# Low parts of the FFN weights on VectorE, one-hot scaling by partition on ScalarE, GpSimd without work in the choosing stage

## The chip, the cores and the metric

One core of one Trainium2 chip. The metric is the device time of one execution in microseconds (us). Before the change the median of 3 runs is 645.91 us (645.58 to 646.16).

## The reference

Input x is one image of 256 channels and 96 x 96 pixels; a pixel is a token, 9216 in all. The layer has two parts:

```python
x = x + conv(_ln_c(x), Wq, bq, Wk, bk, Wv, bv)   # a 1x1 convolution, gated by a frequency filter's result
t = tokens(x)
t = t + ffn(_ln_t(t), mask, wr, br, w1, b1, w2, b2)
# ffn: weights = x @ wr + br
#      idx = the 4607 tokens of largest weight (k - 1, with k = half of 9216)
#      y = (gelu(x[idx] @ w1 + b1) @ w2 + b2) * weights[idx]
#      result = x, with y added at the rows idx
```

In the kernel's launch 9216 tokens of 256 numbers go in and come out; the FFN has 1024 hidden units.

## The kernel before, in words

The kernel is written engine by engine: each engine has its own list of instructions, in the order in which they stand, and semaphores join the lists. VectorE is `dve`, ScalarE `act`, GpSimd `pool`, TensorE `pe`, SyncE (plain DMAs) `sp`. A `wait_ge` holds every later instruction of its engine.

Stages 1 to 3 (to about 327 us) normalise the tokens, compute the value convolution and the gate, write the result of the first part as a table of tokens to memory, write the output of the tokens that are not routed, and leave a weight for every token in `w_all`, 128 partitions x 72 tiles.

Stage 4, the choosing stage, finds the 4607 largest weights. Eleven rounds on VectorE (lines 1040 to 1048) find the threshold three bits at a time: compare with eight candidates, count, let TensorE add the counts over the partitions (L1346), pick a candidate. Each round needs the one before. Then every chosen token gets a slot number. Its high part gives a one-hot of 36 for each of 72 tiles (`oh_hi`, L1079, 128 x 2592 bfloat16), its low part one of 128 (`oh_lo`, L1084, 72 instructions). `oh_id` holds `oh_hi` twice: the first 36 columns of each tile are multiplied by the tile's number (GpSimd, L503), the second 36 by the partition's number (VectorE, L1082). 72 matmuls of `oh_lo` by `oh_id` (L1354, in groups of 12 as the one-hots come) give the list of token numbers, `idx`. L1096 completes it and L1184 copies its first part to `idx_get`.

Beside the rounds the weights of the FFN arrive (SP, L438 and L439). All matmuls of the FFN are made of three products of a high and a low part. ScalarE rounds w1 and w2 to their high parts (L662, L663), GpSimd subtracts these from the weights for the low parts (L488, two instructions, semaphore `w_parts`).

Stage 5 is the FFN: 9 chunks of 512 tokens, numbered (f, b) with f and b from 0 to 2. For each, GpSimd gathers 4 times 128 rows by indirect DMA (L493) and later scatters the results (L499); the gathers of the first three chunks are issued one behind the other. VectorE normalises the rows (`rows_in`, L1112), ScalarE rounds them (`high`, L682), VectorE takes the low part (`low`, L1117), TensorE transposes both (L1366), VectorE and ScalarE copy the results (`channels`, L1134, and `channels_low`, L687). `hidden` (L1381) is 8 groups of 6 matmuls, each group followed by a gelu on ScalarE (L674) into one of 4 buffers and a split into high and low part on VectorE (`splits`, L1141 and L1143), which frees the buffer. `second` (L1395) multiplies by w2. `unrouted` (L1124, L1128) prepares what the result is added to.

Before the loop of stage 5 the first chunk and part of the second are worked in an order written by hand: on VectorE rows_in(0, 0), low, channels, then rows_in(0, 1), low(0, 1), unrouted(0, 0), six of the eight splits, channels(0, 1). TensorE waits for both low weights ahead of hidden(0, 0).

Of the kernel before, what the change touches and what calls it, by code (L numbers as in the profile page):

```python
# [36 lines left out]
TILES = THIRDS * COLS  # L37
# [6 lines left out]
FT = (KEEP + P - 1) // P  # L44
# [53 lines left out]
def layer_kernel(nc, x, wq, wv, bq, bv, wr, wr_c, b2, br, w1, b1, w2, const_f, const_i, const_b, fwd_basis,  # L98
                 inv_basis, out):
    f32, bf16, i32, i16 = mybir.dt.float32, mybir.dt.bfloat16, mybir.dt.int32, mybir.dt.int16  # L100
    u32, f32r = mybir.dt.uint32, mybir.dt.float32r
    ALU = mybir.AluOpType
    ACT = mybir.ActivationFunctionType
# [11 lines left out]
    with ctx:  # L115
# [3 lines left out]
        def sem(name):  # L119
            return ctx.enter_context(nc.semaphore(name))  # L120
# [43 lines left out]
        w1_hi, w1_lo = (sb(f"w1_{x}", [P, HALVES, HID], f32r) for x in ("hi", "lo"))  # L164
        w2_hi, w2_lo = (sb(f"w2_{x}", [P, HT, C], f32r) for x in ("hi", "lo"))
        raw = ExitStack()
        w1_raw = sb("w1_raw", [P, HALVES, HID], until=raw)
        w2_raw = sb("w2_raw", [P, HT, C], until=raw)
# [15 lines left out]
        def const(name):  # L184
            return cf[:, CF[name][0]:CF[name][1]]

        def constb(name):
            return cb[:, CB[name][0]:CB[name][1]]
# [3 lines left out]
        def by_tile(v):  # L192
            return v.rearrange("p (t a) -> p t a", a=1).broadcast_to([P, TILES, FT])
# [64 lines left out]
        oh_hi = words(6500, TILES, FT, dt=bf16).rearrange("p (t s) -> p t s", s=FT)  # L258
# [61 lines left out]
        s4_cnt = sem("s4_cnt")  # L320
        s4_tot = sem("s4_tot")
        s4_hi = sem("s4_hi")
        s4_oht = sem("s4_oht")
        s4_hot = sem("s4_hot")
        s4_ids = sem("s4_ids")
        s4_idx = sem("s4_idx")
# [116 lines left out]
        def _(pool):  # L443
# [39 lines left out]
            gate_add(STEPS - 1, 1)  # L483


            pool.wait_ge(w_hi, 2)
            for raw_w, hi, lo in ((w1_raw, w1_hi, w1_lo), (w2_raw, w2_hi, w2_lo)):
                pool.tensor_tensor(lo[:, :, :], raw_w[:, :, :], hi[:, :, :].bitcast(f32), ALU.subtract).then_inc(w_parts, 1)  # L488


            def gather(b, arrived=None):
                for j in range(TPC):
                    pool.indirect_dma_start(got[b][:, j, :], None, table[:, :],  # L493
# [2 lines left out]
            def scatter(b, short=False, js=range(TPC)):  # L496
                for j in js:
                    n = KEEP - P * (FT - 1) if short and j == TPC - 1 else P
                    pool.indirect_dma_start(out[:, :], bass.IndirectOffsetOnAxis(idx_put[0:n, b, j:j + 1].bitcast(u32), 0),  # L499
                                            res[0:n, j, :], None).then_inc(scat[b], 16)  # L500

            pool.wait_ge(s4_hi, 1)
            pool.tensor_tensor(oh_id[:, :, 0:FT], oh_hi, by_tile(constb("iota")[:, 0:TILES]), ALU.mult).then_inc(s4_oht, 1)  # L503

            pool.wait_ge(table_out, 16 * NCHUNK)
            pool.wait_ge(base_out, 16 * NCHUNK)
# [23 lines left out]
        def _(act):  # L530
# [158 lines left out]
            def stage5(f, b, one=True, two=True):  # L689
# [3 lines left out]
                if two:  # L693
                    high(*earlier(f, b, -2))
                    channels_low(*earlier(f, b, -2))

            act.wait_ge(s4_idx, 1)
            high(0, 0)
            channels_low(0, 0)
# [13 lines left out]
        def _(dve):  # L713
# [365 lines left out]
            dve.tensor_tensor(oh_hi, constb("iota")[:, 0:FT].rearrange("p (a s) -> p a s", a=1).broadcast_to([P, TILES, FT]), by_tile(hi_b),  # L1079
                              ALU.is_equal).then_inc(s4_hi, 1)  # L1080
            dve.wait_ge(s4_hi, 1)
            dve.tensor_scalar(oh_id[:, :, FT:2 * FT], oh_hi, const("part"), None, ALU.mult)  # L1082
            for t in range(TILES):
                ins = dve.tensor_scalar(oh_lo[:, t, :], constb("iota"), lo_f[:, t:t + 1], None, ALU.is_equal)  # L1084
                if t % TPS == TPS - 1:
# [13 lines left out]
            def rows_in(f, b):  # L1099

                c = THIRDS * f + b
                first = isinstance(c, int) and c == 0
                if b > 0:
                    dve.wait_ge(got_in[b], 16 * TPC * (f + 1))
                elif not first:
                    dve.wait_ge(got_in[b], 16 * TPC * f)
                if not isinstance(c, int) or c >= 1:
                    dve.wait_ge(s5_tr, 2 * c)
                for j in range(TPC):
                    if first:  # L1110
                        dve.wait_ge(tile_in[j], 16)
                    ins = dve.tensor_scalar(ln_tok[:, j, :], got[b][:, j, 0:C], got[b][:, j, C:C + 1], got[b][:, j, C + 1:C + 2], ALU.mult, ALU.add)  # L1112
                ins.then_inc(s5_ln, 1)

            def low(f, b):
                dve.wait_ge(s5_lnhi, THIRDS * f + b + 1)
                dve.tensor_tensor(lnt_lo[:, :, :], ln_tok[:, :, :], lnt_hi[:, :, :].bitcast(f32), ALU.subtract).then_inc(s5_lnlo, 1)  # L1117

            def unrouted(f, b):

                c = THIRDS * f + b
                dve.wait_ge(s5_ln, THIRDS * f + b + 1)
                for j in range(TPC):
                    ins = dve.tensor_scalar(got[b][:, j, 0:C], got[b][:, j, 0:C], got[b][:, j, C + 2:C + 3], got[b][:, j, C + 1:C + 2], ALU.mult, ALU.add)  # L1124
                ins.then_inc(s5_unr, 1)
                dve.wait_ge(s5_unr, c + 1)
                for j in range(TPC):
                    ins = dve.scalar_tensor_tensor(got[b][:, j, 0:C], b2_s[:, :], got[b][:, j, C + 3:C + 4], got[b][:, j, 0:C], ALU.mult, ALU.add)  # L1128
                ins.then_inc(s5_base, 1)
# [53 lines left out]
            dve.wait_ge(base_out, 16 * NCHUNK)  # L1183
            dve.tensor_copy(idx_get[:, :, :].rearrange("p b j -> p (b j)"), idx[:, 0:TPS]).then_inc(s5_idx, 1)  # L1184
            dve.tensor_copy(ident_r[:, :], ident).then_inc(ident_in, 1)
            rows_in(0, 0)
            low(0, 0)
            channels(0, 0)
            rows_in(0, 1)
            low(0, 1)  # L1190
            unrouted(0, 0)
            splits(0, 0, range(0, 6))
            channels(0, 1)
# [12 lines left out]
        def _(pe):  # L1206
# [135 lines left out]
            for i in range(n_rounds + 3):  # L1342
# [4 lines left out]
                if prefixes:  # L1347
                    ins = pe.matmul(ps[:, 0, 4:8], constb("tri"), cnt_b[:, 0:4], start=True, stop=True)
                ins.then_inc(s4_tot, 1)
            pe.wait_ge(s4_oht, 1)  # L1350
            for t in range(TILES):
                if t % TPS == 0:
                    pe.wait_ge(s4_hot, t // TPS + 1)
# [51 lines left out]

            pe.wait_ge(ident_in, 1)
            transpose5(0, 0)
            pe.wait_ge(w_parts, 2)
            hidden(0, 0)
            transpose5(0, 1)  # L1410
            for b in range(THIRDS):
                stage5(0, b)
            with pe.Fori(1, FSTEPS - 1) as f:
# [110 lines left out]
```

## Time and profile before

| what | value |
|---|---|
| median of 3 runs | 645.91 us |
| profiled execution | 646.24 us |
| its span, first to last instruction | 644.4 us |
| TensorE busy, matmuls | 467.0 us (72%) |
| VectorE busy | 490.3 us (76%) |
| ScalarE busy | 263.4 us (41%) |
| GpSimd busy | 214.3 us (33%) |
| mean granted clock of TensorE | 0.862 of full speed |

All rows of the trace below are of the profiled execution, in microseconds from the start of its span. PE is TensorE's matmuls, PEld its loads of weights, DVE VectorE, ACT ScalarE, POOL GpSimd, SP SyncE. A row of the timeline gives start, length, engine, line, operation, output<-input, shapes, the number of instructions merged in it, and in brackets the time that the engine idled before it with what the profile takes to have ended that. Starts on one engine can lie a little ahead of the end before, as instructions overlap. A granted clock of 1.00 is 2.4 GHz, 0.50 is 1.2 GHz.

### The profile page before, as it was taken

The page shows a single profiled execution, that of the slowest core. Times are in us where ns is not written, and L with a number is a line of the kernel's source. Part 1 is how long each engine was busy: PE and PEld are TensorE (multiplying, and loading weights), DVE is VectorE, ACT ScalarE, POOL GpSimd, SP SyncE. Part 2 cuts the span into 40 slices and gives each one's busy share as a digit, 9 for nine tenths or more (in the row PEclk, how much of TensorE's full clock was granted, in tenths as well). Part 3 has the DMA queues.
Part 4 walks back from the last instruction along what each step waited for, and adds up shares of the span by engine and source line. Part 5 has one row for each costly group of instructions (what it writes and reads, how often), then busy time and mean ns, then how long its engine had stood idle before and what let it go on. Part 6 is the DMA issues. An engine that isn't in the chain of part 4 may idle for free.

```text
span 644.4 us, 8208 instructions
## 1 busy us (share of the span) xinstructions
PE 467.0 (72%) x2612; PEld 365.6 (57%) x2612; DVE 490.3 (76%) x1075; ACT 263.4 (41%) x413; POOL 214.3 (33%) x146
## 2 busy tenths in 40 slices
PE   0899988859998677873000011899999999999970
PEld 0688876625554344442000011779989989989970
DVE  6799975962789999999988894796866867866410
ACT  2689986904433455544353000442332332332200
POOL 1022322001397373655501323301451451351040
PEclk9999998987998778879555555799999999999995
DMA  9999887033233456435494001200110120110010
GB/s 284 302 268 146 120 128 110 1 91 106 58 101 102 168 173 220 164 134 179 183 387 141 1 0 44 59 1 4 64 59 18 59 59 18 59 59 25 17 58 9
DMA packets 36646, 67.27 MB, mean 104 GB/s; under 512 B 4099, under 2 KB 24710, under 8 KB 36486
## 3 DMA queue, kind: packets, MB, share of 16 engines
q1 hardware_dynamic: 23174, 47.48, 21.6%
q0 software_dynamic: 13440, 19.38, 15.1%
q8 instruction: 18, 0.29, 0.2%
q14 instruction: 14, 0.11, 0.1%
HBM read 33.15 MB, written 23.92 MB: 89 GB/s over the span
## 4 chain that ended last, share of the span: by engine, by line
PE 51%; DVE 29%; issue 7%; DMA 4%; ACT 3%; POOL 1%; SPq 1%; DVEq 1%; ACTq 0%; POOLq 0%
PE ps L1381 16%; PE ps L1395 16%; PE ps L1242 8%; DMA rows<-in_x 4%; PE ps L1216 4%; DVE stats L919 3%; DVE qmax L895 2%; DVE mixed L943 2%; PE ps L1366 2%; DVE arena L1084 2%; ACT vabs L593 2%; PE ps L1229 2%; DVE small L737 2%; DVE arena L1040 1%; DVE arena L1043 1%
## 5 line engine op out<-in xcount | busy, mean ns | idle before, releaser
L1216 PE MATMUL ps<-wq_s,arena 128*128 128x256 f32 x288 | 86.0, 449 | 17.9 <-ACT arena L618 17.9
L674 ACT ACTIVATE act_out<-ps,b_s 128x512 f32<-128x512 f32 x72 | 49.6, 689 | 90.4 <-PE ps L1381 90.4
L1216 PEld LDWEIGHTS ps<-wq_s,arena 128*128 128x128 f32 x288 | 60.0, 221 | 37.6 <-ACT arena L618 22.0
L1395 PE MATMUL ps<-w_hi,hid_hi 128*128 128x256 f32 x288 | 81.3, 282 | 0.0
L1395 PE MATMUL ps<-w_hi,hid_lo 128*128 128x256 f32 x288 | 80.7, 280 | 0.0
L1395 PE MATMUL ps<-w_lo,hid_hi 128*128 128x256 f32 x288 | 80.7, 280 | 0.0
L493 POOL DMA_INDIRECT got<-token_table,idx_get x36 | 37.3, 1037 | 129.5 <-DVE res L1163 104.5
L1242 PE MATMUL ps<-wv_s,vabs 128*128 128x265 f32 x288 | 69.1, 395 | 0.0
L1242 PEld LDWEIGHTS ps<-wv_s,vabs 128*128 128x128 f32 x288 | 54.8, 195 | 9.4
L1381 PE MATMUL ps<-ln_hi,w_hi 128*128 128x512 f32 x144 | 58.1, 403 | 2.4 <-ACT ln_lo L687 1.2
L464 POOL TENSOR_TENSOR rows<-rows,gate 128x1024 f32 (+1 forms) x17 | 46.1, 2715 | 40.3 <-DVE gate L907 40.3
L1381 PE MATMUL ps<-ln_lo,w_hi 128*128 128x512 f32 x144 | 57.9, 402 | 0.0
L1381 PE MATMUL ps<-ln_hi,w_lo 128*128 128x512 f32 x144 | 57.7, 401 | 0.0
L1395 PEld LDWEIGHTS ps<-w_lo,hid_hi 128*128 128x128 f32 x288 | 54.5, 189 | 0.4
L499 POOL DMA_INDIRECT out_tokens<-res,idx_put x36 | 40.0, 1112 | 44.0 <-DVE idx_put L1149 17.2
L1395 PEld LDWEIGHTS ps<-w_hi,hid_hi 128*128 128x128 f32 x288 | 54.5, 189 | 0.4
L1395 PEld LDWEIGHTS ps<-w_hi,hid_lo 128*128 128x128 f32 x288 | 54.5, 189 | 0.0
L1346 PE MATMUL ps<-arena,cb 128*128 128x8 bf16 (+2 forms) x14 | 2.6, 188 | 69.1 <-DVE arena L1043 35.4
L1143 DVE TENSOR_TENSOR hid_lo<-act_out,hid_hi 128x512 fp32r<-128x512 f32 x72 | 49.8, 692 | 2.5
L791 DVE TENSOR_REDUCE ext<-vabs (+1 forms) x36 | 42.0, 1212 | 8.2 <-ACT vabs L553 7.4
L454 POOL DMA_DIRECT2D rows<-bv_s x18 | 23.3, 1296 | 72.0 <-ACT rows L558 72.0
L1141 DVE CAST hid_hi<-act_out 128x512 fp32r<-128x512 f32 x72 | 30.7, 426 | 20.4 <-ACT act_out L674 20.4
(181 smaller groups left out, 958.0 us busy)
## 6 DMA issues: line engine op xcount, KB each, us to landing
rows<-bv_s POOLq DMA_DIRECT2D x18, 530.0 KB, 5.5
token_table<-rows SPq DMA_DIRECT2D x18, 530.0 KB, 4.0
rows<-in_x SPq DMA_DIRECT2D x18, 512.0 KB, 5.2
arena<-in_x SPq DMA_DIRECT2D x18, 512.0 KB, 4.1
out_tokens<-vabs SPq DMA_DIRECT2D x18, 512.0 KB, 5.3
arena<-in_inv_basis SPq DMA_DIRECT2D x18, 256.0 KB, 3.3
w_raw<-in_w SPq DMA_DIRECT2D x2, 1024.0 KB, 6.3
arena<-in_fwd_basis SPq DMA_DIRECT2D x1, 1242.0 KB, 11.5
```

What stands on the lines that cost most here:

```text
L454: pool.dma_start(r, by_channel(bv_s[:, :], TPC, ROW), accum_op=ALU.add).then_inc(s1_biased, 16)
L464: pool.tensor_tensor(r, r, gate_of_third(b), ALU.mult).then_inc(s3_gated, 1)
L493: pool.indirect_dma_start(got[b][:, j, :], None, table[:, :], bass.IndirectOffsetOnAxis(idx_get[:, b, j:j + 1].bitcast(u32), 0)).then_inc( ...
L499: pool.indirect_dma_start(out[:, :], bass.IndirectOffsetOnAxis(idx_put[0:n, b, j:j + 1].bitcast(u32), 0), res[0:n, j, :], None).then_inc(s ...
L674: act.activation(act_out[:, t % 4, :], ps[:, 2 + t % 2, :], ACT.Gelu_apprx_tanh, bias=b1_s[:, t:t + 1]).then_inc(s5_gelu, 1)
L791: ins = dve.tensor_reduce(ext[:, i, bass.ds(c, 1), :].rearrange("p c h -> p (c h)"), v, AX.X, op, apply_absolute_value=True)
L1141: dve.tensor_copy(hid_hi[b][:, t, :], act_out[:, t % 4, :]).then_inc(s5_hi, 1)
L1143: dve.tensor_tensor(hid_lo[b][:, t, :], act_out[:, t % 4, :], hid_hi[b][:, t, :].bitcast(f32), ALU.subtract).then_inc(s5_split, 1)
L1216: ins = pe.matmul(o, lhs[:, h * CHUNK + j * P:h * CHUNK + (j + 1) * P], w[:, h, :], start=False, stop=j % 2 == 1 and h == HALVES - 1)
L1242: ins = pe.matmul(o, v[:, h * CHUNK + j * P:h * CHUNK + (j + 1) * P], wv_s[:, h, :], start=h == 0, stop=h == HALVES - 1)
L1381: ins = pe.matmul(o, w[:, h, ws], x[b][:, h, :], start=i == 0, stop=i == len(products) - 1)
L1395: ins = pe.matmul(o, x[b][:, t, js], w[:, t, :], start=t == 0 and x is hid_hi and w is w2_hi, stop=last)
```

## The change

GpSimd loses both of its pieces of work in the choosing stage. The subtractions for the low parts of w1 and w2 go to VectorE, into the hand-written order at the start of stage 5: w1's behind the copies of L1184 and L1185 and ahead of rows_in(0, 0), w2's between low(0, 1) and unrouted(0, 0). TensorE waits for w1's ahead of hidden(0, 0) and for w2's ahead of the first stage5. The product of `oh_hi` and the tile's number goes from GpSimd to VectorE, in the place of the product with the partition's number, and that goes to ScalarE as an activation with a scale per partition; TensorE waits for ScalarE's instead of GpSimd's.

```diff
--- before.py
+++ after.py
@@ -320,7 +320,7 @@
         s4_cnt = sem("s4_cnt")
         s4_tot = sem("s4_tot")
         s4_hi = sem("s4_hi")
-        s4_oht = sem("s4_oht")
+        s4_ohp = sem("s4_ohp")
         s4_hot = sem("s4_hot")
         s4_ids = sem("s4_ids")
         s4_idx = sem("s4_idx")
@@ -483,11 +483,6 @@
             gate_add(STEPS - 1, 1)
 
 
-            pool.wait_ge(w_hi, 2)
-            for raw_w, hi, lo in ((w1_raw, w1_hi, w1_lo), (w2_raw, w2_hi, w2_lo)):
-                pool.tensor_tensor(lo[:, :, :], raw_w[:, :, :], hi[:, :, :].bitcast(f32), ALU.subtract).then_inc(w_parts, 1)
-
-
             def gather(b, arrived=None):
                 for j in range(TPC):
                     pool.indirect_dma_start(got[b][:, j, :], None, table[:, :],
@@ -498,9 +493,6 @@
                     n = KEEP - P * (FT - 1) if short and j == TPC - 1 else P
                     pool.indirect_dma_start(out[:, :], bass.IndirectOffsetOnAxis(idx_put[0:n, b, j:j + 1].bitcast(u32), 0),
                                             res[0:n, j, :], None).then_inc(scat[b], 16)
-
-            pool.wait_ge(s4_hi, 1)
-            pool.tensor_tensor(oh_id[:, :, 0:FT], oh_hi, by_tile(constb("iota")[:, 0:TILES]), ALU.mult).then_inc(s4_oht, 1)
 
             pool.wait_ge(table_out, 16 * NCHUNK)
             pool.wait_ge(base_out, 16 * NCHUNK)
@@ -694,6 +686,8 @@
                     high(*earlier(f, b, -2))
                     channels_low(*earlier(f, b, -2))
 
+            act.wait_ge(s4_hi, 1)
+            act.activation(oh_id[:, :, FT:2 * FT], oh_hi, ACT.Copy, scale=const("part")).then_inc(s4_ohp, 1)
             act.wait_ge(s4_idx, 1)
             high(0, 0)
             channels_low(0, 0)
@@ -1079,7 +1073,7 @@
             dve.tensor_tensor(oh_hi, constb("iota")[:, 0:FT].rearrange("p (a s) -> p a s", a=1).broadcast_to([P, TILES, FT]), by_tile(hi_b),
                               ALU.is_equal).then_inc(s4_hi, 1)
             dve.wait_ge(s4_hi, 1)
-            dve.tensor_scalar(oh_id[:, :, FT:2 * FT], oh_hi, const("part"), None, ALU.mult)
+            dve.tensor_tensor(oh_id[:, :, 0:FT], oh_hi, by_tile(constb("iota")[:, 0:TILES]), ALU.mult)
             for t in range(TILES):
                 ins = dve.tensor_scalar(oh_lo[:, t, :], constb("iota"), lo_f[:, t:t + 1], None, ALU.is_equal)
                 if t % TPS == TPS - 1:
@@ -1183,11 +1177,18 @@
             dve.wait_ge(base_out, 16 * NCHUNK)
             dve.tensor_copy(idx_get[:, :, :].rearrange("p b j -> p (b j)"), idx[:, 0:TPS]).then_inc(s5_idx, 1)
             dve.tensor_copy(ident_r[:, :], ident).then_inc(ident_in, 1)
+
+            def weights_low(raw_w, hi, lo):
+                dve.wait_ge(w_hi, 2)
+                dve.tensor_tensor(lo[:, :, :], raw_w[:, :, :], hi[:, :, :].bitcast(f32), ALU.subtract).then_inc(w_parts, 1)
+
+            weights_low(w1_raw, w1_hi, w1_lo)
             rows_in(0, 0)
             low(0, 0)
             channels(0, 0)
             rows_in(0, 1)
             low(0, 1)
+            weights_low(w2_raw, w2_hi, w2_lo)
             unrouted(0, 0)
             splits(0, 0, range(0, 6))
             channels(0, 1)
@@ -1347,7 +1348,7 @@
                 if prefixes:
                     ins = pe.matmul(ps[:, 0, 4:8], constb("tri"), cnt_b[:, 0:4], start=True, stop=True)
                 ins.then_inc(s4_tot, 1)
-            pe.wait_ge(s4_oht, 1)
+            pe.wait_ge(s4_ohp, 1)
             for t in range(TILES):
                 if t % TPS == 0:
                     pe.wait_ge(s4_hot, t // TPS + 1)
@@ -1405,9 +1406,10 @@
 
             pe.wait_ge(ident_in, 1)
             transpose5(0, 0)
-            pe.wait_ge(w_parts, 2)
+            pe.wait_ge(w_parts, 1)
             hidden(0, 0)
             transpose5(0, 1)
+            pe.wait_ge(w_parts, 2)
             for b in range(THIRDS):
                 stage5(0, b)
             with pe.Fori(1, FSTEPS - 1) as f:
```

## Rows read from the trace of the kernel before

**Rows 1.** Chain of waits, in order of time: start, length, what.
```profile
407.23 13.65 PE ps L1381 x48
...
423.37 11.43 PE ps L1381 x48
...
602.07 22.72 PE ps L1395 x192
```
**Rows 2.** Timeline of the choosing stage, 349.78 to 360.5, VectorE and GpSimd.
```profile
349.78 0.17 DVE L1048 TENSOR_TENSOR arena<-arena,ci 128x8 int32<-128x8 int32 x1
...
351.35 8.94 POOL L488 TENSOR_TENSOR w_lo<-w_raw,w_hi 128x2048 fp32r<-128x2048 f32 x2 [36.79 <-ACT w_hi L663]
...
352.07 3.80 DVE L1045 TENSOR_TENSOR arena<-arena 128x8 int32<-128x8 int32 x1
...
356.10 4.22 DVE L1048 TENSOR_TENSOR arena<-arena,ci 128x8 int32<-128x8 int32 x1
```
**Rows 3.** Timeline of the one-hots, 371 to 392.
```profile
371.61 2.86 DVE L1079 TENSOR_TENSOR arena<-cb,arena 128x2592 bf16<-128x2592 bf16 x1
374.50 5.26 DVE L1082 TENSOR_SCALAR arena<-arena,cf 128x2592 bf16<-128x2592 bf16 x1
374.55 4.53 POOL L503 TENSOR_TENSOR arena<-arena,cb 128x2592 bf16<-128x2592 bf16 x1 [14.25 <-DVE arena L1079]
379.69 11.78 DVE L1084 TENSOR_SCALAR arena<-cb,arena 128x128 bf16<-128x128 bf16 x72
```
**Rows 4.** Groups by line of ScalarE: count | busy us, mean ns | idle before.
```profile
L662 ACT ACTIVATE w_hi<-w_raw 128x2048 fp32r<-128x2048 f32 x1 | 1.9, 1910 | 15.0 <-DMA w_raw<-in_w 15.0
```
**Rows 5.** Timeline of the first gathers; last, L493 from 395 to 412, min/median/max ns.
```profile
393.74 0.22 DVE L1185 CAST ident_r<-cf 128x128 fp32r<-128x128 f32 x1
395.16 1.09 POOL L493 DMA_INDIRECT got<-token_table,idx_get  x1 [16.09 <-issue]
...
398.12 0.41 DVE L1112 TENSOR_SCALAR ln_tok<-got 128x256 f32<-128x256 f32 x1 [4.16 <-DMA got<-token_table,idx_get]
...
403.48 1.23 DVE L1117 TENSOR_TENSOR lnt_lo<-ln_tok,lnt_hi 128x1024 fp32r<-128x1024 f32 x1 [1.18 <-ACT lnt_hi L682]
...
404.10 1.43 POOL L493 DMA_INDIRECT got<-token_table,idx_get  x1 [0.30 <-issue]
...
L493 POOL DMA_INDIRECT got<-token_table,idx_get x12: 942/947/1426, 395.2 to 409.6; - x12
```
**Rows 6.** Timeline from low(0, 1) to hidden(0, 1), 409.9 to 423.9.
```profile
409.92 1.23 DVE L1117 TENSOR_TENSOR lnt_lo<-ln_tok,lnt_hi 128x1024 fp32r<-128x1024 f32 x1 [1.12 <-ACT lnt_hi L682]
...
411.07 1.38 DVE L1124 TENSOR_SCALAR got<-got 128x256 f32<-128x256 f32 x4
...
414.52 0.69 DVE L1143 TENSOR_TENSOR hid_lo<-act_out,hid_hi 128x512 fp32r<-128x512 f32 x1
...
416.71 0.69 ACT L674 ACTIVATE act_out<-ps,b_s 128x512 f32<-128x512 f32 x1 [0.71 <-PE ps L1381]
...
421.35 0.86 PE L1366 MATMUL ps<-ident_r,lnt_lo 128*128 128x128 f32 x8
421.55 1.22 DVE L1134 CAST ln_hi<-ps 128x1024 fp32r<-128x1024 f32 x1 [1.01 <-PE ps L1366]
422.24 1.02 ACT L687 ACTIVATE ln_lo<-ps 128x1024 fp32r<-128x1024 f32 x1 [0.63 <-PE ps L1366]
...
423.37 0.46 PE L1381 MATMUL ps<-ln_hi,w_hi 128*128 128x512 f32 x1 [1.16 <-DVE ln_hi L1134]
```
**Rows 7.** Pauses of TensorE in stage 3; stretches of 1 us, busy, then PEclk, DMA.
```profile
225.78 1.44 PE L1216 MATMUL ps<-wq_s,arena 128*128 128x256 f32 x5 [1.54 <-ACT arena L618]
...
264.73 2.11 PE L1216 MATMUL ps<-wq_s,arena 128*128 128x256 f32 x5 [1.67 <-ACT arena L618]
...
265.00:266.00 1.00, 1.00 (x4) 0.69 (x4) 1.00 (x1) 1.00 (x2) 1.00 (x1) 0.67 1.05 127
...
268.00:269.00 1.00, 1.00 (x4) 0.48 (x4) 1.00 (x2) 0.00 (x0) 1.00 (x1) 0.62 1.05 422
```

## The prediction

> **What bounds the kernel now.** I read the chain of waits first, then the timeline of its choosing stage engine by engine, then the start of the FFN. From 423.37 on, the chain is TensorE alone, without a pause until the last 192 matmuls end near 624.8 [rows 1]. So whatever moves the start of hidden(0, 1) moves the end by as much; what happens on VectorE, ScalarE and GpSimd behind that point is covered. Ahead of it TensorE does little, and the chain is VectorE's rounds of choosing, the one-hots, the first gathers and the first rows.
>
> In the choosing stage two VectorE instructions stand out [rows 2]. L1045 and L1048 work on 128x8 numbers; L1048 took 0.17 us at 349.78, and L1045 has the same size. While GpSimd made the low weights (two instructions, 8.94 us from 351.35), L1045 took 3.80 and L1048 4.22. L1045 ends near 355.87, just behind the first GpSimd instruction (351.35 + 4.47), and L1048 at 360.32, just behind the second. VectorE was held, not busy. The same shows at the one-hot [rows 3]: L1082 starts at 374.50, GpSimd's L503 runs 374.55 to 379.08, and L1082 ends at 379.76, so only about 0.7 us of its 5.26 are work.
>
> **The change part by part.** Times are those of the profiled execution, 646.24 us around a span of 644.4; the median of the runs shown, 645.91, lies 0.33 lower.
>
> (a) The low weights leave GpSimd. L1045 and L1048 fall back to 0.17 each: 3.63 + 4.05 = **7.68 us gained**, all on the chain, since each round waits for the one before. Nothing else is late there: GpSimd has no other work in this stage, SP has already issued the weights, and ScalarE's high parts were ready when GpSimd started. No DMA is moved.
>
> (b) One-hot scaling. VectorE drops L1082 and takes the product by tile number that GpSimd had. From L1082's start to the next one's, 374.50 to 379.69, are 5.19 us [rows 3]. The new instruction has the size (128x2592 bf16) and kind of L1079, two SBUF operands of which one is broadcast along the row, so I price it like that: 2.86, less the 0.07 by which the next instruction starts ahead of an end (374.50 + 5.26 against 379.69), 2.79. **Gain 2.40 us.** Bounds: 0.7, the free part of L1082 (gain 4.5), and 4.53, GpSimd's own time for it (gain 0.7); I take L1079 as the nearest row.
>
> (c) ScalarE's scaling by the partition's number, also 128x2592. ScalarE took 1.91 for 128x2048 [rows 4]; in proportion 2.4. It starts with VectorE's new product. TensorE, which now waits for it, needs 12 one-hots too: 2.79 + 12 x 11.78/72 = 4.75 us after the same start [rows 3]. So 2.3 us of cover, and ScalarE had no work there: it costs nothing. Without that cover its 2.4 us would lie on the path.
>
> (d) Low parts of w1 on VectorE, ahead of rows_in(0, 0). Length: L1079 took 2.86 for 2592 elements and L1117 1.23 for 1024 [rows 3, 5], 1.04 ns each, so 2.29 for 2048. It starts where L1185 lets it, 393.74 + 0.14 = 393.88 [rows 5], and ends at 396.17. The first row arrives at 398.12, so VectorE itself loses nothing. But the gathers' issue on GpSimd starts at 395.16, inside it. A row shows what such an overlap did: the gather at 404.10 met L1117 (until 404.71) and took 1.43, where the median of the twelve is 0.947 [rows 5]; of 0.61 us overlap 0.48 were added. Here the overlap is 396.17 - 395.16 = 1.01, less the same 0.13: **0.89 us lost**, as the gathers follow back to back and the first rows wait for them. Bounds: 0, and 2.29 if even the start of the issue is pushed behind the instruction.
>
> The Trainium skill (SBUF — State Buffer, section SBUF: two separate sides) says that a VectorE instruction with two SBUF inputs contends for the shared ports only with a GpSimd instruction that reads SBUF. It leaves open whether an indirect DMA's issue is one. If it were none, the sum would be without the 0.89; the 1.43 speaks for the loss.
>
> (e) Low parts of w2, between low(0, 1) and unrouted(0, 0): 2.29 less an overlap of 0.08 with what follows (409.92 + 1.23 against 411.07) = 2.21 us more ahead of unrouted, six splits and channels(0, 1) on VectorE [rows 6]. Before, VectorE had finished the splits 1.01 us ahead of L1134, at 420.54. Now they end at 422.75 and L1134 at 423.97. TensorE's hidden(0, 1) waits for that and for ScalarE's L687, which ended at 423.26; its start at 423.37 follows L687, so L1134 (end 422.77) had slack. Is L687 late as well? The gelu at 416.71 reuses the buffer of the first split, whose second half now ends at 414.52 + 0.69 + 2.21 = 417.42, so that gelu starts 0.7 later; the last two groups of hidden(0, 0) and the transposes move by some 0.3, and L687 ends near 423.6, ahead of L1134. So **0.7 us lost** (423.97 - 423.26). Bounds: 0, and 2.21.
>
> (f) TensorE's own wait for both weights becomes a wait for w1 ahead of hidden(0, 0) and for w2 ahead of stage5; both are done by then (396.17, and about 413.4, on the axis of before). Nothing.
>
> Sum: -7.68 - 2.40 + 0.89 + 0.70 = **-8.49 us**; 646.24 becomes 637.75, the median **637.4**.
>
> **The rivals.** All are given against the median.
> - *TensorE's clock falls in the longer pause.* Between the transposes and hidden(0, 1) TensorE paused 1.16 [rows 6] and would pause about 1.55 (422.5 to 424.07). After a pause of 1.67, ended at 264.73, the clock fell from 2.4 to 1.2 GHz at 265.33 and came back at 268.62; after one of 1.54, ended at 225.78, it did not [rows 7]. 3.3 us at half the rate lose about 1.6, and nothing behind gives it back: **639.0**. For it: the new pause lies between these two. Against: it lies at the shorter one.
> - *The gathers are not held.* The first gather took 1.09 without any VectorE work beside it [rows 5], so lengths differ for other reasons too. Without the 0.89: **636.5**.
> - *Both moved subtractions cost in full.* 2.29 and 2.21 in place of 0.89 and 0.70: +2.9, **640.3**. Against: the overlap row added less than its overlap, and the 1.01 idle in front of L1134.
> - *The new product runs at the rate of the freed L1082*, 0.7 us: **635.3**. Against: L1079 at 2.86.
> - *The change does not do what it says:* the two rounds were long for a reason of VectorE's own, and stay so. Only (b) is gained: 645.91 - 2.40 + 1.59 = **645.1**, no change within what can be told. Against: both ends fall on the GpSimd instructions' ends.
> - *Slower:* TensorE's clock stays at 1.2 GHz from hidden(0, 0) on. It came up during that block before: its 48 matmuls took 13.65, the next 48 11.43 [rows 1]. If it stayed low through both, they would take about 22.9 each, 20.7 more: **658**. About half of a stretch at the low clock is lost, so it decides against the change only from some 17 us more at that clock. Against: VectorE and not TensorE now sets the end of hidden(0, 0), and the block is as dense as before.
>
> **How the numbers follow.** Forecast (637.4, own range 636.7 to 638.2) 0.52; clock falls 0.20; gathers free 0.10; both in full 0.08; fast product 0.05; stalls stay 0.03; slower 0.02. The range for 8 in 10 takes in the first three and their rounding, 636.0 to 639.9, and leaves out 0.18. Faster and slower mean by over 0.2% (1.29 us), about what a measurement of this kernel tells from no change: faster 0.95, same 0.03, slower 0.02.
>
> **What would show it.** (a) every L1045 and L1048 at 0.17 us, and the eleven rounds evenly 2.7 us apart. (b) the product 2.86 us, the first one-hot 2.79 behind its start. (c) ScalarE's instruction over 2 us ahead of TensorE's first one-hot matmul. (d) the first gather near 2.0 us long, the others near 0.95. (e) L1134 without idle time in front of it, hidden(0, 1) starting 0.1 behind L1134's end. A granted clock below 1.00 behind that start would be the first rival. Wrong would be a first gather of 1.1 us or under, a pause above 2 us ahead of hidden(0, 1), or any other wait of TensorE behind it.

## The result, and the profile after

The changed kernel takes 637.23 us (median of 4 runs, 636.73 to 637.75), the kernel before 645.75 (4 runs, 645.39 to 646.16) beside it: a ratio of 0.9866, with a 95% interval from 0.9854 to 0.9879. The profiled execution took 637.75 us with a span of 636.0, where before it was 646.24 and 644.4.

Lines of the changed kernel have other numbers: L1030 is L1024 now, L1045 and L1048 are L1039 and L1042, L1079 is L1073, L1084 is L1078, L1134 is L1128, L687 is L679, L1117 is L1111, L1381 is L1382, L493 is L488, L1112 is L1106, L1143 is L1137, L1184 is L1178, L1354 is L1355, L1366 is L1367, L674 is L666. New are L690 (ScalarE's scaling), L1076 (VectorE's product by the tile's number) and L1183 (VectorE's two subtractions). In the experiments the numbers shift again by a few lines; there the operation and the tile names tell which line is meant.

Four rows cut the span into pieces that can be compared: the first count of the choosing stage, the copy to idx_get, the start of hidden(0, 0), the start of hidden(0, 1). The first two in the timeline of the kernel before; the others of it stand in [rows 1]:

```profile
326.71 0.23 DVE L1030 TENSOR_SCALAR_CACHE_REDUCE arena<-w_all 128x72 f32<-128x72 f32 x1
...
393.66 0.17 DVE L1184 COPY idx_get<-idx 128x12 int32<-128x12 int32 x1
```

The same four in the timeline of the changed kernel:

```profile
327.12 0.23 DVE L1024 TENSOR_SCALAR_CACHE_REDUCE arena<-w_all 128x72 f32<-128x72 f32 x1
...
383.97 0.17 DVE L1178 COPY idx_get<-idx 128x12 int32<-128x12 int32 x1
...
398.49 0.77 PE L1382 MATMUL ps<-ln_hi,w_hi 128*128 128x512 f32 x1 [1.21 <-ACT ln_lo L679]
...
415.23 0.48 PE L1382 MATMUL ps<-ln_hi,w_hi 128*128 128x512 f32 x1 [1.35 <-DVE ln_hi L1128]
```

| stretch (difference of two starts, us) | before | after | moved by | forecast |
|---|---|---|---|---|
| to the first count | 326.71 | 327.12 | +0.41 | 0 |
| choosing: first count to idx_get | 66.95 | 56.85 | -10.10 | -10.08 |
| idx_get to hidden(0, 0) | 13.57 | 14.52 | +0.95 | +0.89 |
| hidden(0, 0) to hidden(0, 1) | 16.14 | 16.74 | +0.60 | +0.70 |
| hidden(0, 1) to the end of the span | 221.03 | 220.77 | -0.26 | 0 |
| span | 644.4 | 636.0 | -8.4 | -8.49 |

The first and the last stretch hold no line that the change touches; they move by some tenths from one execution to the next, also among the runs below. The first one lies between 325.86 and 327.55 us in their profiled executions, 1.7 us apart. So where kernels lie a microsecond or less apart, the stretches behind the first count say more than the medians.

In the choosing stage the held instructions [rows 2] are gone. Groups by line of VectorE, all rounds together (count | busy, mean ns of one | idle before):

```profile
L1039 DVE TENSOR_TENSOR arena<-arena 128x8 int32<-128x8 int32 x11 | 1.8, 167 | 0.4
L1042 DVE TENSOR_TENSOR arena<-arena,ci 128x8 int32<-128x8 int32 x10 | 1.7, 166 | 0.3
```

At the one-hots, where [rows 3] stood, the timeline now has VectorE's product and ScalarE's scaling beside each other, and TensorE's first one-hot matmul 2.5 us behind ScalarE's end (367.22 + 2.45 = 369.67):

```profile
367.21 2.86 DVE L1076 TENSOR_TENSOR arena<-arena,cb 128x2592 bf16<-128x2592 bf16 x1
367.22 2.45 ACT L690 ACTIVATE arena<-arena,cf 128x2592 bf16<-128x2592 bf16 x1 [13.89 <-DVE arena L1073]
369.99 11.79 DVE L1078 TENSOR_SCALAR arena<-cb,arena 128x128 bf16<-128x128 bf16 x72
...
372.17 0.88 PE L1355 MATMUL ps<-arena 128*128 128x72 bf16 x12 [9.81 <-DVE arena L1078]
```

At the first gathers, where [rows 5] stood, the subtraction for w1 lies over the first gather's issue, and that takes 2.34 us instead of 1.09; the first row comes at 389.31, so VectorE itself waits 2.84 us instead of 4.16:

```profile
384.19 2.28 DVE L1183 TENSOR_TENSOR w_lo<-w_raw,w_hi 128x2048 fp32r<-128x2048 f32 x1
385.09 2.34 POOL L488 DMA_INDIRECT got<-token_table,idx_get  x1 [70.13 <-DVE idx_get L1178]
387.74 0.99 POOL L488 DMA_INDIRECT got<-token_table,idx_get  x1 [0.30 <-issue]
...
389.31 0.41 DVE L1106 TENSOR_SCALAR ln_tok<-got 128x256 f32<-128x256 f32 x1 [2.84 <-DMA got<-token_table,idx_get]
```

Ahead of hidden(0, 1), where [rows 6] stood, VectorE has no idle time in front of L1128 any more; the fifth gelu (408.76) waited for the first split and TensorE for the gelu; L1128 ends at 415.13 and L679 at 414.93, so it is VectorE's copy that TensorE waits for:

```profile
402.31 2.29 DVE L1183 TENSOR_TENSOR w_lo<-w_raw,w_hi 128x2048 fp32r<-128x2048 f32 x1
...
408.76 0.69 ACT L666 ACTIVATE act_out<-ps,b_s 128x512 f32<-128x512 f32 x1 [1.88 <-DVE hid_lo L1137]
...
409.50 0.50 PE L1382 MATMUL ps<-ln_hi,w_hi 128*128 128x512 f32 x1 [0.55 <-ACT act_out L666]
...
413.91 1.22 DVE L1128 CAST ln_hi<-ps 128x1024 fp32r<-128x1024 f32 x1
413.91 1.02 ACT L679 ACTIVATE ln_lo<-ps 128x1024 fp32r<-128x1024 f32 x1 [0.62 <-PE ps L1367]
```

Behind 415.23 the chain of waits is TensorE alone until its last products, as before. TensorE's pause there was 1.35 us, and the granted clock stayed at 1.00 through it and the next two microseconds.

### The profile page after: what moved, and what is told of

The parts are those of the page before. It is cut to its first block, busy times and chain, and to the rows that moved or that the text cites. A ratio compares the mean times of both kernels' runs of the same rounds, so it can differ in the third digit from the quotient of the medians.

```text
span 636.0 us, 8209 instructions
## 1 busy us (share of the span) xinstructions
PE 468.9 (74%) x2612; PEld 366.6 (58%) x2612; DVE 484.6 (76%) x1077; ACT 265.8 (42%) x414; POOL 202.3 (32%) x143
## 4 chain that ended last, share of the span: by engine, by line
PE 51%; DVE 31%; issue 7%; ACT 3%; POOL 2%; DMA 2%; DVEq 1%; ACTq 0%; SPq 0%; POOLq 0%
PE ps L1396 16%; PE ps L1382 14%; PE ps L1243 9%; PE ps L1217 4%; DVE stats L913 3%; PE ps L1230 3%; DVE qmax L889 2%; DVE mixed L937 2%; DVE arena L1078 2%; DVE small L731 2%; PE ps L1367 1%; DVE arena L1034 1%; DVE arena L1037 1%; POOL got L488 1%; ACT arena L538 1%
## 5 line engine op out<-in xcount | busy, mean ns | idle before, releaser
L1217 PE MATMUL ps<-wq_s,arena 128*128 128x256 f32 x288 | 89.3, 463 | 16.3 <-ACT arena L610 16.3
L488 POOL DMA_INDIRECT got<-token_table,idx_get x36 | 38.6, 1073 | 184.1 <-DVE res L1157 105.2
L666 ACT ACTIVATE act_out<-ps,b_s 128x512 f32<-128x512 f32 x72 | 49.6, 689 | 91.0 <-PE ps L1382 88.8
L1217 PEld LDWEIGHTS ps<-wq_s,arena 128*128 128x128 f32 x288 | 62.2, 229 | 37.0 <-ACT arena L610 20.3
L1243 PE MATMUL ps<-wv_s,vabs 128*128 128x265 f32 x288 | 67.8, 389 | 0.0
L1382 PE MATMUL ps<-ln_hi,w_hi 128*128 128x512 f32 x144 | 58.0, 403 | 3.1 <-DVE ln_hi L1128 1.3
L1382 PE MATMUL ps<-ln_hi,w_lo 128*128 128x512 f32 x144 | 57.6, 400 | 0.0
L1382 PE MATMUL ps<-ln_lo,w_hi 128*128 128x512 f32 x144 | 57.6, 400 | 0.0
L1137 DVE TENSOR_TENSOR hid_lo<-act_out,hid_hi 128x512 fp32r<-128x512 f32 x72 | 49.9, 692 | 2.5
L599 ACT ACTIVATE arena<-ps 128x1024 f32<-128x1024 f32 x36 | 34.8, 1013 | 26.9 <-PE ps L1313 26.9
```

The source lines that it names most:

```text
L599: act.activation(squares[h].rearrange("p r n -> p (r n)"), ps[:, 2 * h:2 * h + 2, :].rearrange("p a n -> p (a n)"), ACT.Square).then_inc(s ...
L666: act.activation(act_out[:, t % 4, :], ps[:, 2 + t % 2, :], ACT.Gelu_apprx_tanh, bias=b1_s[:, t:t + 1]).then_inc(s5_gelu, 1)
L1137: dve.tensor_tensor(hid_lo[b][:, t, :], act_out[:, t % 4, :], hid_hi[b][:, t, :].bitcast(f32), ALU.subtract).then_inc(s5_split, 1)
L1217: ins = pe.matmul(o, lhs[:, h * CHUNK + j * P:h * CHUNK + (j + 1) * P], w[:, h, :], start=False, stop=j % 2 == 1 and h == HALVES - 1)
L1243: ins = pe.matmul(o, v[:, h * CHUNK + j * P:h * CHUNK + (j + 1) * P], wv_s[:, h, :], start=h == 0, stop=h == HALVES - 1)
L1382: ins = pe.matmul(o, w[:, h, ws], x[b][:, h, :], start=i == 0, stop=i == len(products) - 1)
```

## The experiments

All are read by the same four starts. Times are medians where a ratio of before stands beside them, one run otherwise.

| kernel | time, us | ratio of before (95%) | choosing | to hidden(0, 0) | to hidden(0, 1) | rest of the span |
|---|---|---|---|---|---|---|
| before | 645.75 | 1 | 66.95 | 13.57 | 16.14 | 221.03 |
| after | 637.23 | 0.9866 (0.9854 to 0.9879) | 56.85 | 14.52 | 16.74 | 220.77 |
| after_again | 637.98 | 0.9872 (0.9857 to 0.9887) | 56.86 | 14.39 | 16.73 | 220.83 |
| e1_weights_only | 640.38 | 0.9909 (0.9896 to 0.9922) | 59.27 | 14.37 | 16.78 | 220.88 |
| e2_onehot_only | 642.76 | 0.9949 (0.9937 to 0.9961) | 64.62 | 13.11 | 15.39 | 220.92 |
| e3_no_w1_low | 636.52 | 0.9847 (0.9835 to 0.9860) | 56.88 | 13.09 | 16.74 | 220.87 |
| e4_no_w2_low | 636.36 | 0.9850 (0.9834 to 0.9866) | 56.87 | 14.42 | 15.87 | 220.82 |
| e5_pool_memset | 636.96 | | 56.82 | 14.36 | 16.74 | 221.04 |
| e6_pool_copy | 640.29 | | 59.58 | 14.46 | 16.74 | 220.94 |
| e7_w1_copies | 636.61 | | 56.86 | 13.57 | 16.74 | 220.85 |
| e8_pieces | 637.41 | 0.9854 (0.9838 to 0.9871) | 56.82 | 13.15 | 17.17 | 221.11 |
| e9_w2_halves_late_wait | 637.15 | 0.9861 (0.9846 to 0.9876) | 56.87 | 14.46 | 16.04 | 221.46 |
| e10_pieces_late_wait | 635.86 | 0.9842 (0.9828 to 0.9856) | 56.87 | 13.66 | 15.66 | 221.82 |

**Each part alone.** First the weights without the one-hot part:

```diff
-            act.wait_ge(s4_hi, 1)
-            act.activation(oh_id[:, :, FT:2 * FT], oh_hi, ACT.Copy, scale=const("part")).then_inc(s4_ohp, 1)
-            dve.tensor_tensor(oh_id[:, :, 0:FT], oh_hi, by_tile(constb("iota")[:, 0:TILES]), ALU.mult)
+            dve.tensor_scalar(oh_id[:, :, FT:2 * FT], oh_hi, const("part"), None, ALU.mult)
+            pool.wait_ge(s4_hi, 1)
+            pool.tensor_tensor(oh_id[:, :, 0:FT], oh_hi, by_tile(constb("iota")[:, 0:TILES]), ALU.mult).then_inc(s4_ohp, 1)
```

> The changed kernel with the one-hot scaling as before (GpSimd by the tile's number, VectorE by the partition's number). Theory: the two parts of the gain add. The rounds of choosing stay free of stalls (L1045's and L1048's counterparts at 0.17 us), VectorE's scaling is held by GpSimd again (5.2 us to the next instruction instead of 2.8): 2.4 us above the changed kernel's 637.2, so 639.6 us. Rival, that the long rounds were VectorE's own: two instructions of about 4 us in the rounds again, about 645 us.

The choosing stage took 59.27 us: 7.68 under before, the very sum of the two stretched instructions, and 2.42 above the changed kernel. From the first count to the end it is 2.42 above as well (311.30 against 308.88); the median, 640.38, lies 0.8 above the 639.6 expected, within what the first stretch moves by. The one-hot shows the hold of [rows 3] again, in this kernel's timeline:

```profile
367.11 5.26 DVE L1077 TENSOR_SCALAR arena<-arena,cf 128x2592 bf16<-128x2592 bf16 x1
...
367.15 4.53 POOL L498 TENSOR_TENSOR arena<-arena,cb 128x2592 bf16<-128x2592 bf16 x1 [52.29 <-DVE arena L1074]
```

Then the one-hot part without the weights: the edit above the other way round, in the kernel before.

> The kernel before with the one-hot part of the change alone; GpSimd still makes the low weights in the rounds. Theory: 645.75 - 2.40 = 643.35 us; two rounds still hold an instruction of 3.8 and one of 4.2 us; the one-hot product takes 2.86 us. Rival, that ScalarE's scaling is on the path: its 2.4 us take the gain, 645.7 us.

The choosing stage took 64.62, 2.33 under before, with the two stretched instructions in it (timeline of VectorE):

```profile
351.23 3.85 DVE L1045 TENSOR_TENSOR arena<-arena 128x8 int32<-128x8 int32 x1
...
355.31 4.22 DVE L1048 TENSOR_TENSOR arena<-arena,ci 128x8 int32<-128x8 int32 x1
```

So both parts of the gain stand by themselves: 7.68 + 2.33 = 10.01 of the 10.10. The whole ran 3.3 us faster (0.9949 of 645.75), not 2.4. In the profiled execution the rest lies behind the choosing stage, 0.46 ahead of hidden(0, 0) and 0.75 behind it, and is taken up below.

**What holds what.** Is it any work of GpSimd that stretches the two instructions, or its reading? Two pieces of GpSimd work went back into the rounds of the changed kernel:

```diff
+            pool.wait_ge(w_hi, 2)
+            for raw_w, lo in ((w1_raw, w1_lo), (w2_raw, w2_lo)):
+                pool.memset(lo[:, :, :].bitcast(f32), 0.0).then_inc(w_hi, 1)   # e6: pool.tensor_copy(lo[:, :, :], raw_w[:, :, :])
-                dve.wait_ge(w_hi, 2)
+                dve.wait_ge(w_hi, 4)
```

> The changed kernel, with GpSimd filling w1's and w2's low parts with zeros (two instructions, 128x2048, no SBUF input) in the rounds, ahead of VectorE's subtraction that overwrites them. Theory, that VectorE's two-input instructions are held only by GpSimd work that reads SBUF: no round is longer than 2.7 us. Rival, that any GpSimd instruction holds them: one or two instructions in the rounds as long as the fills, and the time longer by that.

> The changed kernel, with GpSimd copying w1 and w2 into the places of the low parts (two instructions, 128x2048, one SBUF input) in the rounds, ahead of VectorE's subtraction that overwrites them. Theory, that reading SBUF is what holds VectorE's two-input instructions: two instructions in the rounds are stretched to about the length of the copies, and the time grows by about their sum. Rival, that only GpSimd's two-input work does: no round is longer than 2.7 us.

The fills held nothing. VectorE's and GpSimd's timeline with them: GpSimd is busy from 350.94 to 354.49, and the two counterparts of L1045 and L1048 in that time take 0.17.

```profile
350.94 3.55 POOL L488 MEMSET w_lo<- 128x2048 f32 x2 [36.84 <-ACT w_hi L659]
...
351.58 0.17 DVE L1043 TENSOR_TENSOR arena<-arena 128x8 int32<-128x8 int32 x1
351.98 0.17 DVE L1046 TENSOR_TENSOR arena<-arena,ci 128x8 int32<-128x8 int32 x1
```

The copies, hardly longer (3.73 us against 3.55), held both, and cost 59.58 - 56.85 = 2.73 us:

```profile
351.68 3.73 POOL L488 CAST w_lo<-w_raw 128x2048 fp32r<-128x2048 f32 x2 [37.04 <-ACT w_hi L659]
...
352.14 1.45 DVE L1043 TENSOR_TENSOR arena<-arena 128x8 int32<-128x8 int32 x1
353.82 1.61 DVE L1046 TENSOR_TENSOR arena<-arena,ci 128x8 int32<-128x8 int32 x1
```

So a VectorE instruction with two SBUF inputs waits for the end of a GpSimd instruction that reads SBUF, and not for one that only writes it. The Trainium skill (SBUF — State Buffer, section Who interferes with whom) says the same; here the two rows of 0.17 against 1.45 and 1.61 us show it. A second input is not the only thing that is held: the scaling by the partition's number (L1082 before, 5.26 us) has one tensor and a scale per partition, and GpSimd's product held it too.

**The price of w1's subtraction.**

```diff
-            weights_low(w1_raw, w1_hi, w1_lo)
+            act.activation(w1_lo[:, :, :], w1_raw[:, :, :], ACT.Copy).then_inc(w_parts, 1)   # ScalarE, behind w2_hi
```

> The changed kernel without the subtraction for w1's low part (ScalarE copies w1 into its place early in the choosing stage, so the FFN's first product is computed with another low part). Theory: the first gather is no longer held and takes about 1.1 us instead of 2.34; hidden(0, 0) starts 13.6 us behind the copy to idx_get instead of 14.5; 0.9 us below the changed kernel, 636.3 us. Rival, that the subtraction is hidden in the wait and the gather was long for another reason: 637.2 us, first gather still over 2 us.

The first gather was no longer held (timeline):

```profile
383.91 1.09 POOL L488 DMA_INDIRECT got<-token_table,idx_get  x1 [70.14 <-DVE idx_get L1179]
```

hidden(0, 0) came 13.09 behind idx_get instead of 14.52. The price was 1.43 us between these two executions, not 0.9: 1.25 of it is the gather's length. Over all kernels of the table with the whole subtraction in that place the stretch is 14.36 to 14.52, and where its issue begins as early and none of the first four gathers is held it is 13.09 to 13.15 (e2, e3, e8), so the price is 1.2 to 1.4. Against the kernel before beside it the ratio, 0.9847, is 0.0019 lower than the changed kernel's, which is 1.2 us; the two intervals overlap, so it is the stretches that show the price.

Is it the second input that holds the gather? Two copies with one input in the same place:

```diff
-            weights_low(w1_raw, w1_hi, w1_lo)
+            dve.wait_ge(w_hi, 2)
+            dve.tensor_copy(w1_lo[:, :, :], w1_raw[:, :, :])
+            dve.tensor_copy(w2_lo[:, :, :], w2_raw[:, :, :]).then_inc(w_parts, 1)
```

> The changed kernel with two one-input copies (w1 into its low part, w2 into its low part, 128x2048 each, about 1.2 us each) in the place of the subtraction for w1, so the FFN's first product is computed with another low part; w2's is overwritten later as in the changed kernel. Theory, that it is the second SBUF input that holds the gather: the first gather takes about 1.1 us, its end 0.9 us earlier behind the copy to idx_get than in the changed kernel. Rival, that any VectorE instruction on both ports holds it: the gather ends about 0.95 us behind the last copy, so it takes over 2.3 us again.

Neither came true. The timeline:

```profile
383.86 1.22 DVE L1186 CAST w_lo<-w_raw 128x2048 fp32r<-128x2048 f32 x1
384.75 1.58 POOL L488 DMA_INDIRECT got<-token_table,idx_get  x1 [70.12 <-DVE idx_get L1178]
384.99 1.22 DVE L1187 CAST w_lo<-w_raw 128x2048 fp32r<-128x2048 f32 x1
```

The gather took 1.58, between 1.1 and 2.3, and ended at 386.33, 0.12 behind the second copy's end (386.21). Behind the subtraction it ended 0.96 later (387.43 against 386.47), nearly the whole length of an issue. I read this as follows: the copies let it begin and held it at its end; the subtraction held it from its beginning on. For the copies this rests on the ends in one execution. The Trainium skill (SBUF — State Buffer, section A bandwidth-pool intuition that's wrong (but worth ruling out)) has a DMA issued on GpSimd blocked by a VectorE copy until about 115 ns behind the copy's end; the 0.12 us from the copy's end to the issue's fits that. Its section Who interferes with whom says that in an earlier probe a two-input instruction did not stall a DMA, and does not say whether that DMA was an indirect one; here the issue of an indirect one was held, by 1.25 us, and the measurement decides. That the issue first reads its indices and later writes its descriptors, and that these are what is held, fits these rows but was not tried apart.

**The price of w2's subtraction.**

```diff
-            weights_low(w2_raw, w2_hi, w2_lo)
+            act.activation(w2_lo[:, :, :], w2_raw[:, :, :], ACT.Copy).then_inc(w_parts, 1)   # ScalarE, behind w2_hi
```

> The changed kernel without the subtraction for w2's low part (ScalarE copies w2 into its place early in the choosing stage, so the FFN's second product is computed with another low part). Theory: VectorE is idle again for about 1 us ahead of the copy in channels(0, 1), hidden(0, 1) waits for ScalarE's copy, and starts 16.1 us behind hidden(0, 0) instead of 16.7: 0.6 us below the changed kernel, 636.6 us. Rival, that ScalarE's copy is late anyway: 637.2 us. Full price of the subtraction: 2.2 us less, 635.0 us.

VectorE was idle for 0.59 us ahead of its copy, TensorE waited for ScalarE's, and hidden(0, 1) came 15.87 behind hidden(0, 0): 0.87 less, where 0.6 was expected. The ratio, 0.9850, is lower than the changed kernel's, but the intervals overlap; the stretch shows the price. The table says why its size isn't fixed. With the whole subtraction in that place the stretch is 16.73 to 16.78 in every kernel. Without it (before, e4, e2), it is 16.14, 15.87 and 15.39, and goes with the moment when TensorE's clock rises from 1.2 to 2.4 GHz in hidden(0, 0): in these stretches of 1 us of the kernel before, of e4 and of e2 (the third number from the right is the mean granted clock).

```profile
412.00:413.00 1.00, 1.00 (x5) 0.79 (x4) 0.96 (x4) 0.47 (x1) 0.00 (x0) 0.94 0.00 0
```

```profile
401.00:402.00 1.00, 1.00 (x4) 0.80 (x3) 1.00 (x2) 0.54 (x1) 0.22 (x1) 0.58 0.33 93
```

```profile
406.00:407.00 1.00, 1.00 (x5) 0.77 (x4) 0.70 (x1) 0.74 (x2) 0.93 (x1) 0.61 0.53 136
```

All three had 0.50 in the stretch ahead and 1.00 behind. A mean of 0.94 puts the rise at 412.12, 4.9 us behind hidden(0, 0)'s start at 407.23; 0.58 and 0.61 put it at 401.84 and 406.78, 3.9 behind 397.91 and 3.2 behind 403.59. With the whole subtraction the moment of the rise makes no difference: in the changed kernel it lies 4.1 us behind hidden(0, 0)'s start (a mean of 0.73 in 402 to 403), in e1 5.3 (0.53 in 405 to 406), and the stretches are 16.74 and 16.78. So VectorE's longer chain covers an early rise, and the price is 0.6 to 1.4 us with the execution. The rise doesn't account for all of it: e10, below, with a rise 3.9 behind the start, has 15.66 where e4 has 15.87.

**A version without both prices.** The rows ask for smaller pieces: the first gather's issue starts 0.9 us behind w1's subtraction, a piece of 512 elements takes 0.69, and VectorE waits 0.8 to 0.9 us between rows. The main lines of the edit; `weights_low` now also takes the first element, the number of elements, and whether the piece is the last of its weight, which lets TensorE go on:

```diff
+                    if first and j < TPC - 1:                                   # in rows_in, behind a row
+                        weights_low(w1_raw, w1_hi, w1_lo, 512 * (j + 1), 512, j == TPC - 2)
...
+            weights_low(w1_raw, w1_hi, w1_lo, 0, 512, False)                    # ahead of rows_in(0, 0)
...
+            weights_low(w2_raw, w2_hi, w2_lo, 0, 1024, False)                   # behind low(0, 1)
...
+            weights_low(w2_raw, w2_hi, w2_lo, 1024, 1024, True)                 # behind channels(0, 1)
```

> The changed kernel with the subtractions in pieces: w1's in four of 512 elements, one ahead of rows_in(0, 0) and one behind each of its first three row instructions; w2's in two of 1024, one where it stood and one behind channels(0, 1). Theory: the first piece ends before the first gather's issue starts (0.7 against 0.9 us behind it), the others lie in VectorE's 0.8 us waits for rows, w2's first half lies in the 1.5 us of slack that L1134 had, its second in slack of the splits: 0.9 + 0.6 = 1.5 us below the changed kernel, 635.7 us. Rival, that the pieces hold later gathers and the rows of the second chunk come later: 0.6 us or less of gain.

The time was 637.41 us where 635.7 was expected. By the ratios that can't be told from the changed kernel; from the first count on it is 308.25 us against 308.88. The first gather took 1.09 and hidden(0, 0) came 13.15 behind idx_get, as hoped. The later pieces met later gathers (timeline of VectorE and GpSimd):

```profile
389.44 0.95 POOL L488 DMA_INDIRECT got<-token_table,idx_get  x1 [0.30 <-issue]
389.45 0.71 DVE L1185 TENSOR_TENSOR w_lo<-w_raw,w_hi 128x512 fp32r<-128x512 f32 x1
...
390.42 0.67 DVE L1185 TENSOR_TENSOR w_lo<-w_raw,w_hi 128x512 fp32r<-128x512 f32 x1
390.69 1.23 POOL L488 DMA_INDIRECT got<-token_table,idx_get  x1 [0.30 <-issue]
```

The piece at 389.45 began 0.01 behind an issue, and both kept their lengths. The one at 390.42 was under way when the next issue began, and of 0.40 us of overlap that issue took 0.28 more than 0.95. So what holds an issue is a two-input instruction that is under way when it begins; one that begins behind it holds it no more and isn't held.

But hidden(0, 1) came 17.17 behind hidden(0, 0), and TensorE's timeline names the cause:

```profile
414.69 0.50 PE L1388 MATMUL ps<-ln_hi,w_hi 128*128 128x512 f32 x1 [1.76 <-DVE w_lo L1185]
```

The changed kernel lets TensorE wait for w2's low part ahead of stage5(0, 0), whose first work is hidden(0, 1). That reads w1 alone; w2 is read in second(0, 0), 11 us later. The pause was 1.76 us, longer than the one of 1.67 in [rows 7] behind which the clock fell, and here the granted clock stayed at 1.00 in every stretch of 1 us from 412 to 420. Two more kernels move that wait, one with the halves of w2 alone and one with all pieces, beside the changed kernel once more:

```diff
-            pe.wait_ge(w_parts, 2)                       # ahead of stage5(0, 0)
...
+                if isinstance(c, int) and c == 0 and jj == 0:   # in second
+                    pe.wait_ge(w_parts, 2)
```

> The changed kernel itself, beside the next two. Every theory expects its ratio of before: 0.987 of the kernel before, hidden(0, 0) 14.5 us behind the copy to idx_get and hidden(0, 1) 16.74 us behind hidden(0, 0).

> The changed kernel with w2's subtraction in two halves, one where it stood and one behind channels(0, 1), and TensorE's wait for it moved from ahead of hidden(0, 1) to ahead of second(0, 0), the first product that reads w2. Theory: hidden(0, 1) waits for ScalarE's copy again and starts 15.4 to 16.2 us behind hidden(0, 0), by when TensorE's clock rises in that block, and TensorE has no pause behind it: 0.5 to 1.3 us below the changed kernel beside it. Rival, that the second half delays the splits of the second chunk: TensorE pauses behind hidden(0, 1)'s start and the time is within 0.2 us of the changed kernel or above.

> The kernel of the pieces (w1's subtraction in four, w2's in two) with TensorE's wait for w2 moved ahead of second(0, 0). Theory, that in the kernel of the pieces it was this wait that gave the gain back: hidden(0, 0) 13.15 us behind the copy to idx_get as there, hidden(0, 1) 15.4 to 16.2 us behind hidden(0, 0) instead of 17.17, no pause behind: 1.9 to 2.7 us below the changed kernel beside it, some 635 us. Rival, that the second half on VectorE itself is in the way: hidden(0, 1) still about 17 us behind hidden(0, 0), or pauses of TensorE behind it, and under 1 us of gain.

With the halves of w2 alone hidden(0, 1) came 16.04 behind hidden(0, 0), 0.7 earlier, but the rest of the span grew by 0.6: the second half moves VectorE's later work, and TensorE pauses at the transposes of the third chunk (0.32 us at 432.09, behind VectorE's lnt_lo). Its time, 637.15, is not to be told from the changed kernel's 637.98, and from the first count on the two profiled executions take 308.83 and 308.81 us: the rival.

With all pieces the two stretches were 13.66 and 15.66 (14.39 and 16.73 beside it), and the rest 1.0 longer. The late wait did what the theory said of it (15.66 instead of 17.17), but TensorE pauses behind hidden(0, 1)'s start too, as the rival said. The median, 635.86, is 2.1 us under the changed kernel in the same series, and the intervals of the two ratios just miss each other. Not all of this is the edit's: from the first count on the profiled executions take 308.01 and 308.81 us, and 1.1 of the 1.9 between their spans lie ahead of the first count (326.39 against 327.49), where nothing was edited. So 0.8 us are shown, and not the 1.9 to 2.7 expected. A gather held by single pieces cost some of the rest (1.43 us for the fourth, at 388.32 in its timeline); of the 1.0 behind hidden(0, 1), 0.4 lie in that block, where a gelu and with it TensorE waits for a split, and 0.5 at the transposes of the third chunk.

## Why the prediction was right, point by point

The measured 8.52 us (645.75 - 637.23) lie closer to the forecast 8.49 than the terms do: (a) to (c) hold, (d) hides two misses, (e) varies with the execution, and the stretches that the change doesn't touch moved by +0.41 and -0.26. The last few tenths are luck.

(a) Held instructions: 7.68 forecast, 7.68 measured (e1). (b) The product by tile number: 2.40 forecast, 2.33 (e2) and 2.42 (e1 against after). L1079 was the right neighbour: 2.86 both. (c) ScalarE: 2.4 forecast, 2.45 measured, 2.5 us ahead of TensorE.

(d) Here the sum came out right (0.89 forecast, +0.95 measured) and a premise did not. The forecast took from [rows 5] that 0.13 of an overlap is not added (its terms, 1.01 less 0.13, give 0.88). That held to the hundredth: the subtraction lay over the issue for 1.38 us (385.09 to 386.47), and 2.34 - 1.09 = 1.25 were added. The step that failed is the start of the issue, left at 395.16 as before. In the kernel before it began 1.50 us behind the start of the copy to idx_get, in every other kernel here 1.11 or 1.12. So it began 0.38 earlier than forecast and was held 0.36 longer. That the two cancel is not chance: the end of a held issue follows the subtraction's end, by 0.96 us, whenever the issue began, and the subtraction ended where it was forecast (2.50 us behind the copy's start; 2.51 forecast). The gather's end moved by 0.87 (3.46 us behind the copy's start against 2.59). But as a price in the changed kernel 0.89 is too low: without the subtraction hidden(0, 0) comes 1.2 to 1.4 earlier (e3), because the change would then keep the early start. Why the issue began later before isn't shown; it began early in e1 and in e2, which each have one of GpSimd's two pieces of work.

(e) 0.70 forecast, 0.60 measured. The mechanism was as told: L1128 without idle time, ending behind L679, hidden(0, 1) 0.1 behind it; the fifth gelu waited for the first split, and TensorE paused 0.55 us for it. What was not seen is that the price depends on the clock's rise (0.6 to 1.4): the forecast's rows are of an execution with a late rise, 4.9 us behind hidden(0, 0)'s start, in which the price is the lowest seen.

(f) Nothing, in the changed kernel. e8 shows what that wait costs once w2 comes later than channels(0, 1).

The rivals: the clock didn't fall, but the pause was 1.35 and not 1.55, shorter than both of [rows 7], so the changed kernel itself didn't try this one; e8's pause of 1.76 did, without a fall. In [rows 7] the clock came back at 268.76, as a mean of 0.62 gives it, and not at 268.62, which changes that rival's 1.6 us to 1.7. The gathers were held (e3); neither subtraction cost its full 2.29 and 2.21; the product did not run at L1082's rate; the stalls went; and the clock rose in hidden(0, 0) as before.

## What to carry to other kernels

Look for an instruction whose length is out of line with its size and compare its end with the ends of another engine's work: two instructions of 0.17 us that took 4 were worth more than all else in this stage. A two-input instruction of VectorE waited for GpSimd work that was reading SBUF, and the issue of an indirect DMA waited for a two-input instruction that was under way when it began. So a subtraction moved into VectorE's wait for gathered rows can delay those rows; let it end ahead of the first issue (e8), or begin behind an issue's start. Put a wait for an operand ahead of the instruction that reads it, not ahead of the block: work that is split or moved later otherwise holds the block (17.17 us against 15.66 here). And compare variants that lie close together by stretches that hold the edit, not by the whole time.

## What was not expected of the hardware

An indirect DMA's issue that begins while a two-input instruction of VectorE is under way ends nearly a whole issue behind that instruction: 0.96 us for the first gather (1.09 alone), 0.81 to 0.83 for later ones beside it (0.95 alone; [rows 5], e8, e10). A two-input instruction that begins behind the issue's start doesn't hold it. Beside one-input copies it ended 0.12 us behind the last of them, in the one run that has them. GpSimd fills of the same target hold no VectorE instruction of two inputs, where copies of about the same length do. The start of the first gather's issue behind the copy to idx_get differs by 0.38 us between the kernel before and all others, for a reason that stays open.
